# Layer 1's attention: fp32 scores from masked keys in eight-head steps, with GpSimd between the maximum and the exponential

**Profile.** The page is one execution under the profiler, slowest core; times in us unless marked ns, Lnnn a source line. Parts: engine busy times, 40 slices in busy tenths (PEclk is TensorE's granted clock), DMA queues, the critical chain, the costliest instruction groups (busy, mean ns, idle before and its releaser), DMA issues.

```text
span 179.1 us, 4497 instructions; the slowest of 8 cores (175.3 to 179.1 us)
## 1 busy us (share of the span) xinstructions
PE 144.4 (81%) x1658; PEld 113.9 (64%) x1658; DVE 105.3 (59%) x447; ACT 95.6 (53%) x252; POOL 23.3 (13%) x53
## 2 busy tenths in 40 slices
PE   0699998977799999946969983799598774986864
PEld 0386677866698999934546771446386563874754
DVE  1474554455335224739848784567368757789573
ACT  2333754743673355126977771278668833439640
POOL 6200024100300000007000001003000101004341
PEclk9999999999999999999997997569969998599999
DMA  5876686786450000001550000001100000000000
GB/s 131 175 264 175 219 225 155 204 236 180 136 130 4 0 0 0 0 2 46 105 117 4 0 0 4 2 2 22 66 4 0 4 0 2 0 2 4 15 2 15
DMA packets 6469, 11.85 MB, mean 66 GB/s; under 512 B 1664, under 2 KB 4368, under 8 KB 6304
## 3 DMA queue, kind: packets, MB, share of 16 engines
q1 hardware_dynamic: 6160, 11.37, 23.8%
q10 hardware_dynamic: 288, 0.20, 0.5%
HBM read 10.85 MB, written 0.72 MB: 65 GB/s over the span
## 4 chain that ended last, share of the span: by engine, by line
PE 58%; DVE 14%; ACT 8%; DMA 7%; issue 5%; SPq 5%; POOL 1%; DVEq 0%; ACTq 0%; POOLq 0%
PE bank L1172 8%; PE bank L1156 7%; PE bank L1076 5%; PE bank L979 5%; PE bank L1065 4%; DMA q_half<-q_dram 4%; PE bank L1213 4%; PE bank L1092 3%; PE bank L989 3%; PE bank L1003 3%; SPq L475 3%; ACT soft L742 2%; PE bank L869 2%; DMA xs<-x_in 2%; PE bank L1230 2%
## 5 line engine op out<-in xcount | busy, mean ns | idle before, releaser
L1448 DVE CUSTOM_DVE_ANT_0 soft<-bank,mbias 128x256 f32<-128x256 f32 x64 | 24.2, 420 | 14.3 <-PE bank L1065 11.7
L742 ACT ACTIVATE soft<-soft,nmax 128x256 f32<-128x256 f32 x64 | 27.7, 498 | 7.5 <-DVE nmax L1448 5.3
L1076 PE MATMUL bank<-idt,soft 128*128 128x128 f32 x128 | 22.4, 304 | 0.3 <-ACT soft L742 0.2
L1076 PEld LDWEIGHTS bank<-idt,soft 128*128 128x128 f32 x128 | 15.8, 153 | 6.9 <-issue 3.3
L710 ACT ACTIVATE soft<-hid,nmax 128x160 f32<-128x160 f32 (+7 forms) x32 | 10.7, 404 | 13.5 <-DVE nmax L1414 11.4
L1583 DVE SCALAR_TENSOR_TENSOR bs<-bank,comb,bs 128x128 f32<-128x128 f32 x30 | 9.1, 346 | 14.7 <-PE bank L1172 14.4
L1414 DVE CUSTOM_DVE_ANT_0 hid<-bank,shift_bias 128x160 f32<-128x160 f32 (+7 forms) x32 | 8.0, 305 | 11.8 <-PE bank L989 11.8
L1156 PE MATMUL bank<-xT,w_s 128*128 128x256 f32 (+1 forms) x64 | 13.6, 357 | 0.1
L734 ACT ACTIVATE pT<-bank 128x512 f32<-128x512 f32 x16 | 9.5, 594 | 4.4 <-PE bank L1076 4.3
L1455 DVE COPY pT<-bank 128x512 f32<-128x512 f32 x16 | 11.0, 688 | 0.9 <-PE bank L1076 0.9
L1156 PEld LDWEIGHTS bank<-xT,w_s 128*128 128x128 f32 x64 | 10.5, 191 | 1.4 <-issue 0.3
(11 more groups left out here) (189 smaller groups left out, 285.3 us busy)
## 6 DMA issues: line engine op xcount, KB each, us to landing
w_s<-w_in SPq DMA_DIRECT2D x8, 512.0 KB, 5.7
wm_s<-wm_in SPq DMA_DIRECT2D x3, 576.0 KB, 5.4
k_stack<-k_dram SPq DMA_DIRECT2D x6, 192.0 KB
row<-rows_in SPq DMA_DIRECT2D x1, 640.0 KB, 6.1
q_half<-q_dram SPq DMA_DIRECT2D x6, 96.0 KB
wf_s<-wf_in SPq DMA_DIRECT2D x1, 512.0 KB, 4.9
wa_s<-wa_in SPq DMA_DIRECT2D x1, 384.0 KB, 4.3
k_dram<-k_parts SPq DMA_DIRECT2D x6, 64.0 KB, 3.1
```

What stands on the lines that cost most here:

```text
L742: t.done(act.activation(p_s[:, m % 3, lo:hi], sc_s[:, m % 3, lo:hi], ACT.Exp, bias=nmax[:, m % HEADS, j:j + 1], scale=-1.0), exped)
L1076: ins = pe.transpose(bank_[:, to:to + P], p_s[:, e % 3, lo:lo + P], idt[:, :])
L1448: t.done(v.tensor_tensor_reduce(sc_s[:, m % 3, lo:hi], bank_[:, at:at + SEQ], add, -SCALE, BIG, ALU.add, ALU.min, nmax[:, m % HEADS, j:j + ...
```

**Old kernel.**

- time, 2 runs: 180.76 and 193.38 us
- profiled execution: 180.94 us; slowest core's span 179.1 us
- busy share of the span: TensorE 81%, VectorE 59%, ScalarE 53%, GpSimd 13%
- chain by engine: TensorE 58%, VectorE 14%, ScalarE 8%, DMA 7%, DMA queues of SyncE 5%
- scores on TensorE (L1065), 80 to 147 us: 7.3 + 6.6 + 4.2 us
- values products (L1092), x256: 9.1 us
- mask and maximum on VectorE (L1448), 128x256 x64: 24.2 us, 420 ns each
- copies out of PSUM: ScalarE (L734) x16, VectorE (L1455) x16: 9.5 us and 11.0 us, 594 and 688 ns each

**Computes.**

```python
x = x + relative_causal_attention(layernorm(x), ctx)      # layer 0, 16 heads of 8
x = x + moe_top2_gelu(layernorm(x))
# layer 1: a decoder block (self attention, cross attention, feed-forward)
def _mha(q_in, k_in, v_in, mask, ...):                    # 16 heads, dk = 8
    q = q_in @ Wq + bq;  k = k_in @ Wk + bk;  v = v_in @ Wv + bv
    scores = einsum('bhqd,bhkd->bhqk', q, k) / sqrt(dk)
    scores = where(mask == 0, -1e9, scores)
    return einsum('bhqk,bhkd->bhqd', softmax(scores), v) @ Wo + bo
t = layernorm(x)
y = layer_norm(t + _mha(t, t, t, mask_s)); y = layer_norm(y + _mha(y, ctx, ctx, mask_c))
x = x + layer_norm(y + ff(y))
x = x + moe_top4_silu_with_shared_expert(layernorm(x))
```

**Modification.** The unit of two heads becomes an octet: a run has two octets of eight heads. The keys are masked instead of the queries: four copies of k, each with one head in every group of four heads kept, so that a 32-row tile of TensorE gives one head. The projection of k for self attention is evicted as four masked copies (two by VectorE, two by ScalarE), that of the context's keys by ScalarE and then by GpSimd. Both tiles use this path; the bf16 parts and all their DMAs are gone. Softmax is in another order: VectorE as before, then GpSimd subtracts the maximum, TensorE transposes the centred scores, and ScalarE's exponential is the eviction of the transposed bank. There are four score banks, each with the scores of two heads; feed-forward banks move to M and O, and the list of turns and the locks follow.

```diff
-    "mixture": (lambda s: s[0] == "m1" and s[2] == 0 or s[0] == "q" or s[0:2] == ("down", 0),
-                lambda s: s == ("back", s[1], "m1") or s[0] == "q" or s[0:2] == ("down", 0)),
+    "mixture": (lambda s: s[0] == "m1" and s[2] == 0 or s[0] == "unit" and s[2][1] == 0,
+                lambda s: s == ("back", s[1], "m1") or s[0] == "unit" and s[2][1] == AT_MAX[-1]),
...
+OCTETS = 2
+AT_SCORES, AT_MAX, AT_WEIGHTS, AT_VALUES, AT_RESULT = (0, 2), (0, 1, 2, 3), (1, 3, 4, 5), (4, 6), (5, 7)
...
-        FF_UP, FF_DOWN = ((H[0], H[1]), (R[1], R[2])), (Y, O)
+        FF_UP, FF_DOWN = ((M, O), (R[1], R[2])), (M, O)
...
# GpSimd
+            def masked_keys():
+                g.wait_ge(k2_ready, 1)
+                for j in range(QUADS):
+                    t.done(g.tensor_scalar(km[:, 1, j, :], k2_nat[:, :], col[:, COL_ROW + j:COL_ROW + j + 1], None, ALU.mult), km_pool)
+            def unit(u, m0):
+                if u not in AT_MAX:
+                    return
+                h = 2 * m0 + AT_MAX.index(u)
+                for k in range(4):
+                    x = sc_s[:, soft_slot(h, k), :]
+                    g.wait_ge(scored, 4 * h + k + 1)
+                    t.done(g.tensor_scalar(x, x, nmax[:, top_slot(h, k):top_slot(h, k) + 1], None, ALU.subtract), centred)
...
# ScalarE
-                    t.done(act.activation(pT[:, e % 8, :], turn_bank(e)[:, :], ACT.Copy), pt_act)
...
-                        t.done(act.activation(p_s[:, m % 3, lo:hi], sc_s[:, m % 3, lo:hi], ACT.Exp,
-                                              bias=nmax[:, m % HEADS, j:j + 1], scale=-1.0), exped)
...
+                    for e in range(2):
+                        act.wait_ge(ptT, 2 * h + e + 1)
+                        t.done(act.activation(pT[:, (2 * h + e) % 8, :], TURN_BANKS[e][:, :], ACT.Exp, scale=-1.0), weights)
...
# TensorE
-                        if own_path(b):
-                            mine = slice(HG * DH * j, HG * DH * (j + 1))
-                            q, k = q_own_head[mine, u, :], k_full[a][mine, :]
-                        else:
-                            q, k = q_half[:, head, :], k_stack[:, a - 1, head, :]
...
+                    for half in range(2):
+                        for c in range(4):
+                            bank_ = SCORE_BANKS[c]
+                            mine = slice(32 * c, 32 * (c + 1))
+                            if half == 0:
+                                free(bank_)
+                            ins = pe.matmul(bank_[:, SEQ * half:SEQ * (half + 1)], q_l1[mine, b, :], km[mine, a - 1, 2 * i + half, :],
+                                            start=True, stop=True)
...
+                    for e in range(2):
+                        bank_ = TURN_BANKS[e]
+                        free(bank_)
+                        for half in range(2):
+                            k = 2 * e + half
+                            pe.wait_ge(centred, 4 * h + k + 1)
+                            for tc in range(TILES):
+                                at = SEQ * tc + P * half
+                                ins = pe.transpose(bank_[:, at:at + P], sc_s[:, soft_slot(h, k), P * tc:P * (tc + 1)], idt[:, :])
...
# VectorE
-            def own_heads(a, part):
-                v.wait_ge(q_own_proj, a)
-                for k in range(GROUP * part, GROUP * (part + 1)):
-                    t.done(v.tensor_scalar(q_own_head[:, k, :], M[:, 0:P], col[:, COL_BQ + a:COL_BQ + a + 1],
-                                           col[:, COL_OWN + k:COL_OWN + k + 1], ALU.add, ALU.mult), q_own)
...
+                    for e in range(2):
+                        c = 2 * (i % 2) + e
+                        v.wait_ge(qk, 4 * (h // 2) + c + 1)
+                        for half in range(2):
+                            k = 2 * e + half
+                            t.done(v.tensor_tensor_reduce(sc_s[:, soft_slot(h, k), :], SCORE_BANKS[c][:, SEQ * half:SEQ * (half + 1)],
+                                                          mbias[:, a - 1, b, :], -SCALE, BIG, ALU.add, ALU.min,
+                                                          nmax[:, top_slot(h, k):top_slot(h, k) + 1]), scored)
```

More of the change, by code:

```diff
@@ L30 @@
 HEADS, DH = 16, 8
-PARTS = 3
-STACK = PARTS * PARTS * DH
 SCALE = DH ** -0.5
@@ L45 @@
 CHF = 4
-GROUP = 4
+QUADS = HEADS // 4
 VCOL = DH + 1
@@ L68 @@
 COL_CAUSAL = COL_OWN + HG
-NCOL = COL_CAUSAL + BLK
+COL_BKM = COL_CAUSAL + BLK
+NCOL = COL_BKM + QUADS
 ROW_BV, ROW_BO, ROW_G, ROW_B, ROW_R, ROW_FB2 = 0, 3, 5, 8, 11, 12
@@ L89 @@
 SETS = LATE + 1
[L92 to L102, removed]
+UNIT_STEPS = AT_RESULT[1] + 1
 class Tally:
@@ L129, in units @@
 def units(a, b):
-    return [("unit", b, (a, u)) for u in range(unit_steps(a))]
+    return [("unit", b, (a, u)) for u in range(UNIT_STEPS)]
 def layer0():
@@ L155, in layer1 @@
     first, second = ((1, 2), (3, CLUMPS1))[b]
[L157 to L161, removed]
+    return (units(1, b) + [("turn_a", b, None), ("out", b, 1)] + norm(b, "X1", 0)
+            + [("turn", b, None), ("q", b, 2), ("base", b, "ca")] + units(2, b)
             + [("turn_a", b, None), ("out", b, 2)] + norm(b, "X1", 1) + [("turn", b, None), ("base", b, "ff"), ("up", b, None),
@@ L174 @@
     "scores": (lambda s: s[0] == "unit" and s[2][1] == 0,
[L175 to L179, removed]
-    "mixture": (lambda s: s[0] == "m1" and s[2] == 0 or s[0] == "q" or s[0:2] == ("down", 0),
-                lambda s: s == ("back", s[1], "m1") or s[0] == "q" or s[0:2] == ("down", 0)),
+               lambda s: s[0] == "unit" and s[2][1] == AT_MAX[-1]),
+    "weights": (lambda s: s[0] == "unit" and s[2][1] == AT_WEIGHTS[0],
+                lambda s: s[0] == "unit" and s[2][1] == AT_WEIGHTS[-1]),
+    "values": (lambda s: s[0] == "unit" and s[2][1] == AT_VALUES[0],
+               lambda s: s[0] == "unit" and s[2][1] == AT_RESULT[-1]),
+    "mixture": (lambda s: s[0] == "m1" and s[2] == 0 or s[0] == "unit" and s[2][1] == 0,
+                lambda s: s == ("back", s[1], "m1") or s[0] == "unit" and s[2][1] == AT_MAX[-1]),
 }
@@ L381, in build @@
         q_proj, k_proj, v_proj, v_ready = sem("q_proj"), sem("k_proj"), sem("v_proj"), sem("v_ready")
[L382 to L392, removed]
+        q_ready, k2_ready, km_act, km_dve, km_pool = (sem(n) for n in ("q_ready", "k2_ready", "km_act", "km_dve", "km_pool"))
+        qk, scored, centred, ptT = sem("qk"), sem("scored"), sem("centred"), sem("ptT")
+        weights, pv = sem("weights"), sem("pv")
         o_saved, o_turned, o_norm = sem("o_saved"), sem("o_turned"), sem("o_norm")
@@ L431, in hid0, with head_at, soft_slot, top_slot @@
             return hid[:, j, :, :] if j < SLOTS0 else hid_more[:, j - SLOTS0, :, :]
-        def score_place(b, m, j):
-            if own_path(b):
[L436 to L448, removed]
+        def head_at(c, o, half):
+            return QUADS * c + 2 * o + half
+        def soft_slot(h, k):
+            return (4 * h + k) % 12
+        def top_slot(h, k):
+            return (4 * h + k) % HEADS
         def pair_width(s):
@@ L475, in load @@
                 sp.dma_start(dst, src).then_inc(into, 16)
[L477 to L510, removed]
             tiled = [t_.rearrange("b (c p) d -> p (b c) d", p=P) for t_ in (x, ctx, out)]
@@ L627, in _ @@
             last = Last()
-            for kind, b, arg, n, _, _ in STEPS:
+            for kind, b, arg, n, _, first in STEPS:
                 if kind == "m1":
@@ L640, in _ @@
                     base(b, arg, last("norm", b))
-                if kind == "k":
-                    keys = k_full[arg]
-                    keys_ready = k_whole[arg]
-                if kind == "split" and arg == "k":
-                    g.wait_ge(keys_ready, 1)
-                    split(n_of["k"], keys, k_parts, k_res, k_high, k_rest, k_mid, k_split)
-                    n_of["k"] += 1
-                if kind == "split" and arg == "q":
-                    g.wait_ge(q_whole, n_of["q"] + 1)
-                    split(n_of["q"], q_full, q_parts, q_res, q_high, q_rest, q_mid, q_split)
-                    n_of["q"] += 1
+                if kind == "km" and arg == 2:
+                    masked_keys()
+                if kind == "unit":
+                    unit(arg[1], first)
                 last.note(kind, b, n)
@@ L666, in turn @@
                 t.done(act.activation(dst, M[:, 0:width(b)], ACT.Copy), turn_read)
-            def high(full, parts, saved, whole, ready):
-                for before in saved:
-                    act.wait_ge(*before)
-                t.settle(whole)
-                t.done(act.activation(parts[:, 0, :], full[:, :], ACT.Copy), ready)
             def take_ctx():
@@ L725, in pair, with unit, queries @@
                     t.done(act.activation(o_s[:, :, :].rearrange("p a x -> p (a x)"), O[:, :], ACT.Copy), pair_o)
-            def unit(a, u, m0):
-                m, e = m0 + u, m0 + u - 2
-                if 0 <= u - 2 < unit_count(a) and e % 2 == 0:
```

(163 more changed lines are left out.)

112 lines of the change are left out of this document (22 added, 90 removed).

**Outcome.** Run time went up by 9.1%.

The changed kernel took 197.02 us (median of 11 runs), the kernel before 181.49 us (10 runs): ratio 1.0911, 95% interval 1.0858 to 1.0963. It is slower by 9%.

A forecast was written before the change was run, and what follows sets the result against it. How early tile 1's last values product in layer 1's attention comes was to decide, with GpSimd fitting beside TensorE's 10 to 12 us a run: 180.9 - 12 (waits) + 1 (latency) - 4 (throughput) = 166 us, range 158 to 176.

The forecast's parts named there:

- GpSimd's price: New GpSimd stage of 64 subtractions, bracketed by a 396 ns cast and a 726 ns two-input operation: 25 to 46 us.
- The way to the other side: GpSimd and VectorE hinder each other, or the subtraction takes about 1 us: about 185 us; slower by over 2%, chance 0.06.
- The waits that go: Waits on the chain of layer 1's attention that the change deletes: DMA trips of tile 1's queries, tile 0's masked queries; 12 us.
- 4 for throughput: Less ScalarE, VectorE and TensorE score work in layer 1's attention, counted as 4 us on the path.
- added 1 back: Exposed latency of the new per-octet pipeline, about 1 us returned out of the 12 us saved.
- the second DMA trip: Tile 1's queries through DRAM, from the query's eviction at 121.46 to the scores at 129.81: cost 8.3 us.
- the first trip: Tile 1's queries through DRAM, the load that ended at 93.86 us: left TensorE idle for 1.4 us.
- the masked queries: Tile 0's eight masked queries hold the chain 2.65 us at 110.35, with half-clock TensorE around it.
- ScalarE's 32 evictions: ScalarE in layer 1's attention: 32 evictions of 594 ns shape, some 19 us in place of 35.
- the 32 us of tail: Tile 1's feed-forward and experts after its last values product, some 35 us, left alone by the change but for its banks.
- The scores on TensorE: Attention scores shrink from 18 us to an estimated 10, since four 32-row tiles run side by side.
- The transposes and values products: TensorE's attention work said to be kept: 22.4 us of transposes and 9 us of values products.

**Why the prediction was wrong.**

The forecast was 166 us (158 to 176), faster with a chance of 0.86. The change made the kernel 9.1% slower, 197.0 us.

**Main cause: one GpSimd subtraction with a scalar pointer (a tensor minus one value per partition), 128x256 fp32, takes 926 ns, and there are 64 in a stretch of 78 us.** The stretch is layer 1's attention, from VectorE's first row maximum to the last attention result. The subtractions sum to 57.8 us and stand back to back for 28.8 us in the two self attentions. With the subtraction left out the kernel took 176.7 us; with a 400 ns copy in its place 179.5 us; with the same subtraction written as an operation on two tensors, 612 ns, it took 182.0 us beside 182.7 us for the kernel before. Form alone is worth the 9%.

**The step that failed** was GpSimd's price, which the forecast held to fit beside TensorE's work. It was bracketed by the nearest rows, a cast of 396 ns below and a two-input operation of 726 ns above, as if a tensor with a per-partition scalar had to lie between one input and two. It lay above both: 58 us and not 25 to 46. The forecast said that GpSimd barely fits at the upper end. At 612 ns it waited only 0.5 to 1.0 us after each eight heads of the self attentions, and at 926 ns not at all, so the edge lies near there. No run measured 726 ns.

**The way to the other side** was named: that GpSimd and VectorE hinder each other, or that the subtraction takes about 1 us, with 185 us as the time. But slower by over 2% got a chance of 0.06, and the time was 12 us too low. It took GpSimd's sum as filling the stretch with nothing else. In fact two saturated blocks had a hole of 11.4 us between them, since tile 0's cross attention cannot be scored before its norm and query projection, and these stood in the list behind the end of tile 1's run, which GpSimd also delayed. Moving them ahead of it gained only 1 us (195.95 us): the hole broke into three with 8.9 us in all, the stretch shortened by 2.7 us, and the tail behind it grew by 2.1 us at a lower granted clock (0.71 in place of 0.84). Hindrance between GpSimd and VectorE does not explain the price: the 64 subtractions took 922 to 1006 ns with a median of 923, and they followed each other at 0.90 us while VectorE was idle.

The Trainium skill, GPSIMD Engine Reference, section 3.1, puts a two-input elementwise operation at about 2.6 cycles per element at 1.2 GHz, which for 256 elements would be an estimate of 0.56 us. The broadcast form agrees: eight in 4.61 us, 0.58 us each. Two full tensors took 726 ns, with 454 ns for 128 columns, so 2.1 ns for one more column, where the same rate gives an estimate of 2.2; the rest of the 726 ns does not grow with the columns. The Trainium skill, GPSIMD Engine Reference, section 4.1, says that one-input operations are "roughly line-rate"; the casts of the kernel before agree, with 290 ns for 128 columns and 396 ns for 256, so 0.83 ns for one more column, but the subtraction with a scalar pointer at 926 ns does not, and the measurement decides.

**The waits that go** were a second miss. The forecast took 12 us off for DMA trips and masked queries that it read on the chain of waits, 4 for throughput, and added 1 back: 15 us in all. With no subtraction at all the stretch shrank from 65.8 to 56.5 us on the slowest cores, 9.3 us, and from a median of 63.1 to 56.6 us over the eight cores. The term that was mis-sized is the second DMA trip, put at 8.3 us. The chain of tile 1 did lie on it for that long, but TensorE had tile 0's work to do meanwhile and waited 1.94 us (the first line, with its wait; the second is the window of the trip, with TensorE busy 6.41 of 8.35 us):

```profile
129.81 0.87 PE L1065 MATMUL bank<-k_stack,q_half 72*128 72x256 bf16 x4 [1.94 <-DMA q_half<-q_dram]
121.46:129.81 8.35, 6.41 (x68) 3.96 (x69) 4.22 (x18) 6.02 (x15) 1.56 (x4) 1.00 0.16 47
```

With 1.4 us for the first trip and 2.65 us for the masked queries that is 6 us of idle TensorE, and not 12.

A later start of the stretch was not in the sum either. On core 0, with the full clock in both kernels, the first maximum came 3.8 us after layer 1's first norm before (78.57 to 82.41) and 5.2 us after the change (77.40 to 82.61). The chain there runs through the masked copies of the keys, 1.0 us on VectorE and then 1.0 us on ScalarE. On the slowest core of the changed kernel the granted clock was 0.50 to 0.53 from 81 us on, and the same way took 5.9 us (79.50 to 85.37). The other 1.7 us of the 3.7 lie ahead of that norm, where two different cores are compared.

So even a free GpSimd stage gives 176.7 us and not 166. One thing that stayed: VectorE had no score for 11.0 us (from 102.2 to 113.3) between the self and the cross attentions, where the kernel before had none for 11.2 us (103.7 to 114.9). Placing tile 0's queries sooner closed nearly half of it and made that kernel 2.5% slower: even on the cores with nearly full clock the stretch grew by 4 us. Whether another order could use the hole stays open.

**What came out as said:** ScalarE's 32 evictions took 18.8 us (19 forecast), no DMA wait is left on the chain of the stretch, and the 32 us of tail did not move. The scores on TensorE shrank from 18 us, but to 12.5 and not 10. The transposes and values products were to stay at 22.4 and 9 us and took 26.5 and 11.8, at the lower granted clock; without subtractions they took 18.4 and 8.5. None of this decided the time, since ScalarE then waited 24.9 us for transposes and the transposes for GpSimd.

**What to carry to other kernels.**

Price a new stage from a row with the same instruction form, not only the same shape, and where no such row exists let the range reach the point at which the stage would saturate. Compare the stage's sum with the stretch it must hide in: up to 37 us of it cost 2.3% here, the next 21 us 9.2%. Before a wait on the chain is counted as time to be saved, look at what the busiest engine does during it: of 8.3 us on the chain TensorE had waited 1.9. If GpSimd must subtract a per-partition scalar in fp32, try the two-tensor form with a broadcast operand: 612 in place of 926 ns.

**What the runs showed of the hardware.**

- GpSimd, 128x256 fp32: copy 400 ns, two-tensor with a broadcast second operand 612 ns (0.58 us apart when back to back), two full tensors 726 ns, tensor and scalar pointer 923 ns (0.90 us apart). The multiplication of the context's keys by a column has the same form, and the same price:

```profile
L528 POOL TENSOR_SCALAR km<-k_nat,col 128x256 f32<-128x256 f32 x4 | 3.6, 921 | 0.0
```

- The same subtraction takes VectorE 350 ns, yet put there it cost more than on GpSimd in its two-tensor form (190.2 us beside 180.95 before, against 182.0 beside 182.7). VectorE also takes the maxima in the same queue; that this is the reason is argued, and no run isolates it.
- With GpSimd as the pacemaker the granted clock from 84 to 163 us was 0.74 on the slowest core, without subtractions from 84 to 143 us 0.97, and the same 128 transposes were busy 26.5 and 18.4 us. Here a longer stage on another engine went with a lower clock and longer work on TensorE itself, though GpSimd still set the time: 78.0 us of stretch at 0.74 and 77.6 at 0.81.
